# The y product over both float16 parts of q at once, and the biases in four column groups

### What does this kernel compute?

```python
xn = _ln(x, ln_w, ln_b)
q = softmax((xn @ Wq + bq).reshape(b, t, h, dh), axis=-1)
k = softmax((xn @ Wk + bk + (1.0 - src_mask) * -1e6).reshape(b, t, h, dh), axis=1)
v = ((xn @ Wv + bv) * src_mask).reshape(b, t, h, dh)
att = einsum('bnhd,bnhl->bhdl', k, v)          # one 64 x 64 matrix per item and head
y = einsum('bnhd,bhdl->bnhl', q, att)          # the y product
scale, shift = split((silu(emb) @ W_emb + b_emb)[:, None, :], 2, axis=2)
return x + silu(_ln(y, ln2_w, ln2_b) * (1 + scale) + shift) @ W_out + b_out
```

### What does the change do?

For the y product, q's two parts are now laid out by heads: 64 channels of hi and 64 of lo of one head make 128 stationary rows. att_twice holds each head's 64 x 64 matrix in both halves of the partitions, once as hi and once as lo, so one head takes two matmuls of 64 columns over 128 rows, and the lo with lo term, left out before, is now in. ScalarE copies the parts across the halves, and the y product waits for these copies too.

The three biases are no longer made with ln_b widened to 128 columns (v and q) or with single columns (k): each block of 128 rows of the weights goes to a column group of 32 columns of its own, ScalarE copies the four partial rows to SBUF, and a second small matmul with a matrix whose rows 0, 32, 64 and 96 are ones adds them up. The opening is also put in another order on every engine: the lo parts of wk are made on GpSimd and no longer on VectorE, v_scaling has fewer small steps, VectorE takes the statistics of item 2 after the y products of item 0, item 2's x is turned after item 1's q, and a quarter of item 2's k products moves ahead of item 1's last y product.

```diff
         kT = sb("kT", [P, NF, S])
         kq_split = sb("kq_split", [P, NF, 2, S], F16)
-        k_split, q_split = kq_split, kq_split
+        k_split, q_split = kq_split, kq_split[:].rearrange("p t a (h d) -> p t (a h d)", d=DH).rearrange("p t (h a d) -> p t h a d", h=H, a=2)
         k = sb("k", [P, NF, 2, NT, P], F16)
         q = sb("q", [P, NT, D])
-        qT = sb("qT", [P, NT, 2, NF, P], F16)
+        qT = sb("qT", [P, NT, H, P], F16)
         v = sb("v", [P, NT, D])
         v_split = sb("v_split", [P, NT, 2, D], F16)
         att_sum, att = sb("att_sum", [P, NF, DH]), sb("att", [P, NF, DH])
-        att_hi, att_lo = sb("att_hi", [P, NF, P], F16), sb("att_lo", [P, NF, P], F16)
+        att_twice = sb("att_twice", [P, 2, NF, 2, DH], F16)
         yhat = sb("yhat", [P, NT, D])
         h = sb("h", [P, NT, D])
...
         cond_half = sb("cond_half", [P, NE * B])
         cond_silu = sb("cond_silu", [P, NE, 2, B])
-        lnb_wide = sb("lnb_wide", [P, NF, P])
+        lnb_cols = sb("lnb_cols", [P, NF, P // NF])
+        quarters = sb("quarters", [P, P])
         bq_all, bv_all, bo_all = sb("bq_all", [P, D]), sb("bv_all", [P, D]), sb("bo_all", [P, D])
         ones_row = sb("ones_row", [1, P])
         bk_col, bk_shift = sb("bk_col", [P, NF]), sb("bk_shift", [P, NF])
...
         LOW, HIGH = (bank[1], bank[2], bank[3], bank[0]), (bank[4], bank[5], bank[6], bank[7])
-        ATT_BANK, SIDE_BANK, COND_BANK, BK_BANK = bank[0], bank[7], bank[4], bank[5]
+        ATT_BANK, SIDE_BANK, COND_BANK, BK_BANK = bank[0], bank[7], bank[4], bank[7]
+        PART_BANK = {"k": bank[7], "v": bank[4], "q": bank[5]}
+        PART_ROWS = {"k": mod_all[:, 0, :], "v": mod_all[:, 1, :], "q": mod_all[:, 0, :]}
         EMB_BANK, BQ_BANK = bank[1], bank[2]
         TOP_BANK = {"k": bank[6], "v": bank[6], "q": bank[6], "mod": bank[3]}
...
                 else:
                     sync.wait_ge(emb_done, 1)
                 sync.wait_ge(qlo_ready, NT * i + t + 1)
-                turn(qT, q_split, t, q_turned[t])
+                sync.dma_start_transpose(qT[:, t], q_split[:, t].rearrange("p h a d -> p (h a d)")).then_inc(q_turned[t], 16)
             def turn_h(j, t):
                 if j:
...
                     nc.gpsimd.tensor_tensor(xin[:, n % NX, t, :], xin[:, n % NX, t, :], bo_all[:], ALU.add).then_inc(xres_ready, 1)
             rstd_of_x0(0)
+            nc.gpsimd.memset(quarters[:], 0.0).then_inc(quarters_clear, 1)
+            pool.wait_ge(quarters_clear, 1)
+            for b in range(NF):
+                nc.gpsimd.memset(quarters[b * P // NF:b * P // NF + 1, :], 1.0).then_inc(quarters_ready, 1)
+                pool.wait_ge(quarters_ready, b + 1)
             rstd_of_x0(1)
             def h_low(j, t):
...
             def q_low(i, t):
                 pool.wait_ge(qhi_ready, NT * i + t + 1)
-                nc.gpsimd.tensor_tensor(q_split[:, t, LO], q[:, t, :], q_split[:, t, HI], ALU.subtract).then_inc(qlo_ready, 1)
+                nc.gpsimd.tensor_tensor(q_split[:, t, :, LO, :], q[:, t, :].rearrange("p (h d) -> p h d", h=H), q_split[:, t, :, HI, :],
+                                        ALU.subtract).then_inc(qlo_ready, 1)
             def weight_low(m, raw, hi, lo, done):
                 n = WEIGHT_ORDER.index(m)
                 for f in range(NF):
                     pool.wait_ge(whi_ready, NF * n + f + 1)
-                    pool.wait_ge(wscaled_ready, NF * (n - 1) + f + 1)
+                    pool.wait_ge(wscaled_ready, NF * n + f + 1)
                     nc.gpsimd.tensor_tensor(lo[:, f, :], raw[:, f, :], hi[:, f, :], ALU.subtract).then_inc(done, 1)
             def x_low(n, t):
...
                 nc.gpsimd.tensor_tensor(x_split[:, t, LO], xhat[:, t, :], x_split[:, t, HI], ALU.subtract).then_inc(xplo_ready, 1)
             def first_body():
+                weight_low("k", wk_raw, wk_hi, wk_lo, wlo_ready)
                 weight_low("v", wv_scaled, wv_hi, wv_lo, wvqlo_ready)
-                for f in range(NF):
-                    k_low(0, f)
+                weight_low("q", wq_scaled, wq_hi, wq_lo, wvqlo_ready)
+                k_low(0, 0)
+                k_low(0, 1)
                 rstd_of_x(1)
-                weight_low("q", wq_scaled, wq_hi, wq_lo, wvqlo_ready)
+                k_low(0, 2)
+                k_low(0, 3)
                 for t in range(NT):
                     x_low(1, t)
                 for t in range(NT):
                     q_low(0, t)
+                weight_low("o", wo_raw, wo_hi, wo_lo, wolo_ready)
+                k_low(1, 0)
+                k_low(1, 1)
                 rstd_of_x(2)
+                k_low(1, 2)
+                rstd_of_y(slice(0, NT), NT, 0)
+                k_low(1, 3)
+                for t in range(NT):
+                    x_low(2, t)
                 pool.wait_ge(bias_loaded, 16 * 3)
                 residual(0)
-                for t in range(NT):
-                    x_low(2, t)
-                k_low(1, 0)
-                k_low(1, 1)
-                rstd_of_y(slice(0, NT), NT, 0)
-                k_low(1, 2)
-                k_low(1, 3)
-                weight_low("o", wo_raw, wo_hi, wo_lo, wolo_ready)
             def body(i):
                 if i > 1:
...
             nc.scalar.dma_start(mask_lines[:], mask_rows.rearrange("b (t p) -> (b t) p", p=P)).then_inc(rows_loaded, 16)
             nc.scalar.dma_start(cond_rows, cond).then_inc(cond_loaded, 16)
+            def bias_part(m):
+                act.wait_ge(part_done[m], 1)
+                if m == "q":
+                    act.wait_ge(bk_done, 1)
+                nc.scalar.activation(PART_ROWS[m], PART_BANK[m][:], ACT.Copy).then_inc(part_ready[m], 1)
             x_normalise(0, 0)
             x_normalise(0, 1)
+            act.wait_ge(par_ready, 1)
+            nc.scalar.activation(lnb_cols[:], par[:, ROW["ln_b"]:ROW["ln_b"] + NF].unsqueeze(2).to_broadcast([P, NF, P // NF]),
+                                 ACT.Copy).then_inc(lnb_ready, 1)
             x0_high(0)
             x0_high(1)
             cond_T = COND_BANK[:, 0:NE * B]
...
             x0_high(2)
             x0_high(3)
             weight_hi("k", wk_raw, wk_hi)
-            act.wait_ge(par_ready, 1)
-            nc.scalar.activation(lnb_wide[:], par[:, ROW["ln_b"]:ROW["ln_b"] + NF].unsqueeze(2).to_broadcast([P, NF, P]),
-                                 ACT.Copy).then_inc(lnb_ready, 1)
+            bias_part("k")
+            weight_scaled("k", wk_raw, wk_raw)
+            bias_part("v")
             mask_penalty(0)
-            for f in range(NF):
-                weight_hi("v", wv_raw, wv_hi, (f,))
-                weight_scaled("v", wv_raw, wv_scaled, (f,))
+            bias_part("q")
+            for m, raw, scaled, hi in (("v", wv_raw, wv_scaled, wv_hi), ("q", wq_raw, wq_scaled, wq_hi)):
+                for f in range(NF):
+                    weight_hi(m, raw, hi, (f,))
+                    weight_scaled(m, raw, scaled, (f,))
             def half_tanh(j, t):
                 if j == 0:
...
                 act.wait_ge(att_ready, i + 1)
                 for e in range(2):
                     lanes = slice(e * DH, (e + 1) * DH)
-                    nc.scalar.activation(att_hi[lanes, :, lanes], att[lanes, :, :], ACT.Copy).then_inc(atthi_ready, 1)
+                    nc.scalar.activation(att_twice[lanes, HI, :, e, :], att[lanes, :, :], ACT.Copy).then_inc(atthi_ready, 1)
+                for e in range(2):
+                    lanes, others = slice(e * DH, (e + 1) * DH), slice((1 - e) * DH, (2 - e) * DH)
+                    nc.scalar.activation(att_twice[others, HI, :, e, :], att[lanes, :, :], ACT.Copy).then_inc(attcross_ready, 1)
+            def att_low_across(i):
+                for e in range(2):
+                    lanes, others = slice(e * DH, (e + 1) * DH), slice((1 - e) * DH, (2 - e) * DH)
+                    act.wait_ge(attlo_ready, 2 * i + e + 1)
+                    nc.scalar.activation(att_twice[others, LO, :, e, :], att_twice[lanes, LO, :, e, :], ACT.Copy).then_inc(attcross_ready, 1)
             def x_split_high(n, t):
                 if n < B:
...
                 mask_penalty(1)
                 att_high(0)
                 q_exp_high(0, 3)
+                att_low_across(0)
                 weight_hi("o", wo_raw, wo_hi)
                 weight_scaled("o", wo_raw, wo_raw)
+                k_parts(1)
                 for t in range(NT):
                     x_split_high(2, t)
-                k_parts(1)
             def body(i):
                 if i == 1:
...
                 for t in range(3):
                     q_exp_high(i, t)
                 if i + 1 < B:
+                    q_exp_high(i, 3)
                     att_high(i)
-                    q_exp_high(i, 3)
                 else:
                     q_exp(i, 3)
                     att_high(i)
                     q_high(i, 3)
+                att_low_across(i)
                 if i + 1 < B:
                     mask_penalty(i + 1)
```

(175 more changed lines are left out.)

21 lines of the change are left out of this document (4 added, 17 removed).

### What did one profiled run look like?

The page is one execution under the profiler, slowest core; times in us unless marked ns, Lnnn a source line. Parts: engine busy times, 40 slices in busy tenths (PEclk is TensorE's granted clock), DMA queues, the critical chain, the costliest instruction groups (busy, mean ns, idle before and its releaser), DMA issues.

```text
span 800.1 us, 14183 instructions
## 1 busy us (share of the span) xinstructions
PE 772.9 (97%) x5017; PEld 392.0 (49%) x5017; DVE 717.5 (90%) x1392; ACT 494.1 (62%) x1168; POOL 399.8 (50%) x401
## 2 busy tenths in 40 slices
PE   6999789999999999999999999999999999999976
PEld 5445345454554545454454545445454544545442
DVE  5898999999899898989989898998989899998895
ACT  4568575585847567584746659474756847473651
POOL 1373955554536446453545546344555544454642
PEclk9999899999999999999999999999999999999989
DMA  9845866767667676757768675776868576483625
GB/s 321 289 87 125 180 108 176 135 164 162 122 169 156 173 141 154 163 122 175 146 172 158 164 142 142 154 152 170 153 165 145 151 157 128 119 164 88 132 53 159
DMA packets 292560, 122.75 MB, mean 153 GB/s; under 512 B 267820, under 2 KB 268536, under 8 KB 292488
## 3 DMA queue, kind: packets, MB, share of 16 engines
q1 hardware_dynamic: 292352, 121.74, 67.4%
q10 hardware_dynamic: 136, 0.10, 0.0%
HBM read 38.90 MB, written 16.84 MB: 70 GB/s over the span
## 4 chain that ended last, share of the span: by engine, by line
PE 81%; DVE 13%; ACT 2%; DMA 2%; issue 2%; POOL 1%; POOLq 0%; DVEq 0%; ACTq 0%; SPq 0%
PE bank L1214 74%; PE bank L1357 3%; DVE yhat L921 1%; DVE v_split L906 1%; PE bank L1291 1%; DMA hT<-xh_split 1%; DVE y_stats L981 1%; DVE yhat L976 1%; PE bank L1246 1%; DVE x_stats L723 1%; DVE yhat L914 1%; DVE kT L888 1%; DVE q_max L934 1%; DVE q L931 1%; DVE q_sum L940 1%
## 5 line engine op out<-in xcount | busy, mean ns | idle before, releaser
L1214 PE MATMUL bank<-wo_hi,hT 128*128 128x512 f16 x512 | 157.5, 383 | 5.9 <-DMA hT<-xh_split 4.9
L1214 PE MATMUL bank<-wv_hi,xT 128*128 128x512 f16 x512 | 156.5, 382 | 4.5 <-DVE yhat L976 4.5
L1214 PE MATMUL bank<-wq_hi,xT 128*128 128x512 f16 x512 | 155.1, 379 | 0.2 <-POOL wq_lo L427 0.2
L416 POOL TENSOR_TENSOR kq_split<-kT,kq_split 128x512 f16<-128x512 f32 x64 | 81.2, 1277 | 131.6 <-ACT kq_split L590 131.5
L603 ACT ACTIVATE q<-q,q_bias 128x64 f32<-128x64 f32 x512 | 128.7, 334 | 23.8 <-DVE q_bias L936 23.4
L1214 PE MATMUL bank<-xT,wk_hi 128*128 128x512 f16 x480 | 142.8, 379 | 0.0
L583 ACT ACTIVATE kT<-kT,k_bias 128x512 f32<-128x512 f32 x64 | 45.7, 714 | 155.9 <-DVE k_bias L897 155.9
L420 POOL TENSOR_TENSOR kq_split<-q,kq_split 128x512 f16<-128x512 f32 x64 | 74.3, 1160 | 117.4 <-ACT kq_split L607 117.4
L412 POOL TENSOR_TENSOR xh_split<-h,xh_split 128x512 f16<-128x512 f32 x63 | 79.1, 1265 | 57.8 <-ACT xh_split L578 57.8
L1214 PE MATMUL bank<-wv_lo,xT 128*128 128x512 f16 x256 | 98.0, 383 | 0.0
L1214 PE MATMUL bank<-wo_lo,hT 128*128 128x512 f16 x256 | 97.8, 382 | 0.0
(11 more groups left out here) (179 smaller groups left out, 1413.1 us busy)
## 6 DMA issues: line engine op xcount, KB each, us to landing
xin<-in_x SPq DMA_DIRECT2D x15, 1024.0 KB, 5.2
out<-xin SPq DMA_DIRECT2D x15, 1024.0 KB, 5.0
mod_all<-mod_rows_scratch SPq DMA_DIRECT2D x16, 512.0 KB, 4.2
mask_raw<-in_mask_BxSx_fk SPq DMA_DIRECT2D x16, 256.0 KB, 5.7
xin<-in_L_cond_W_emb SPq DMA_DIRECT2D x2, 1024.0 KB, 14.2
xin<-in_x SPq DMA_DIRECT2D x4, 256.0 KB, 4.0
h<-in_L_cond_Wk SPq DMA_DIRECT2D x4, 256.0 KB, 5.4
q<-in_L_cond_Wv SPq DMA_DIRECT2D x1, 1024.0 KB, 7.9
```

The costliest lines, as they stand in the source:

```text
L416: nc.gpsimd.tensor_tensor(k_split[:, f, LO], kT[:, f, :], k_split[:, f, HI], ALU.subtract).then_inc(klo_ready, 1)
L1214: last = nc.tensor.matmul(dst, left, right, start=(n == 0), stop=(n == len(pairs) - 1))
```

### How fast was the old version?

| | |
|---|---|
| median of 3 runs | 802.94 us (802.13 to 803.12) |
| the profiled execution | 801.88 us, span 800.1 us |
| TensorE (PE) busy | 772.9 us, 97% |
| VectorE (DVE) busy | 717.5 us, 90% |
| ScalarE (ACT) busy | 494.1 us, 62% |
| GpSimd (POOL) busy | 399.8 us, 50% |
| the chain that ended last | PE 81%, DVE 13% |
| from 80 to 100 us | PE busy 15.47 us, DVE 19.86 us, granted clock 0.83 |
| from 140 to 190 us | PE busy 49.42 us, DVE 46.77 us, granted clock 1.00 |
| from 750 to 800 us | PE busy 39.04 us, granted clock 0.93 |
| longest waits of PE after the opening | 4.5 us for yhat, 4.3 us for att_lo (both once), 4.9 us for hT (four times) |
| a copy of one half of att to att_hi (ACT) | 0.415 us median, two an item |

### Did it help?

The kernel needs nearly the same time, 0.14% more.

The new kernel takes 803.56 us (802.96 to 804.37, 20 runs) against 802.89 us (801.03 to 803.36, 20 runs) for the kernel before. The ratio is 1.0014, 95% interval 1.0008 to 1.0020: slower by 0.14%, where 786 us was forecast.

A forecast was written before the change was run, and what follows sets the result against it. The prediction took TensorE, busy 97% of the span, as the bound: 803 - 6 (start) - 11 (items) + 1 (last item's copies) = 787 us, perhaps 1 less from a smoother start; 786 us expected, between 778 and 795.

The forecast's parts named there:

- the y product: Each item: 64 matmuls of 64 columns at 31 ns, 2.0 us for 2.7, saving 0.7 us, 11 us over 16.
- TensorE's work: Whole kernel: about 8 us of TensorE go at the start, and 11 us over the 16 items.
- The feared case: Y product: full-width loads not hidden, 56 ns a matmul, 3.6 us an item, kernel near 811 us; chance of slower 0.06.
- The new bias work: Start: three parts 3 us, two row sums 0.9 us each, four k columns 0.45 us each.
- what the opening gives: Start: of about 8 us less TensorE work, 6 us counted, as TensorE waits and VectorE is full from 80 to 120 us.
- that VectorE keeps up: Middle items: VectorE busy some 45 of every 50 us, room for about 4 us an item, so TensorE savings show in full.
- the end: Last item: TensorE already waits for att_lo, so the added ScalarE copies across partitions cost about 1.3 us.
- the forecast 0.7: Each item: 0.7 us saved by the y product going from 2.7 to 2.0 us.

### Why was the prediction wrong?

The main cause: the change reorders the work around the attention so that GpSimd is at work while VectorE makes the two lo parts of att: on q's last tile during the first subtraction, on its additions to xin during the second. These 64 x 256 subtractions then take 1276 ns each in the mean instead of 414, 1.7 us more an item, and VectorE with ScalarE becomes the limit: the chain that ended last, 81% TensorE before, is 60% VectorE and 27% ScalarE. With nothing changed but that GpSimd starts the additions after the subtractions, the pair took 1.6 us instead of 2.6 and the kernel 791.6 us instead of 803.6, 10 us less than the kernel before. With nothing but the reordering in the kernel before, that kernel took 809.8 us instead of 802.1. The four copies across the halves that ScalarE has more are not the cause: the new kernel without them took 801.3 us, at the same 46.52 us an item. The gain in TensorE's work is real and was hidden behind this. The reordering can't simply be undone either: the new kernel with the old order took 805.5 us, since q's last tile then comes too late and TensorE waits for it in eight items.

**Right in size, in part by luck: the y product.** It was forecast that 64 matmuls of 64 columns keep the attention's pace of 31 ns, load included, so 2.0 us an item where 48 of 128 columns took 2.7 us. They take 2.03 us, 29 ns apart, and a full load takes 99 ns as before. The feared case, 56 ns each and 811 us, did not come. But the attention was no measure of this pace. Its matmuls have 128 columns and go in pairs, one of a pair for each 64 columns of the array (tile_position in the kernel). In the kernel before, from 253.13 us on, the two of a pair start 3 to 4 ns apart and the next pair 52 to 53 ns behind them. So a pair takes 56 ns, as long as one y matmul of 128 columns did, and the 31 ns are 1.98 us over 64 matmuls, two of which always run side by side. The forecast came out because the new matmul runs alone but has half the columns: 29 ns is about half of 56. That full-width loads hide behind 64 columns was shown by the new kernel alone. The Trainium skill, "TensorE: Matmul & The Clock Gate", section "Back-to-back issue gap", puts the isolated gap of a matmul of 1 to 64 columns at about 60 cycles, a floor near 25 ns; the measured 29 ns, with a load for each matmul, lies close to it.

**About right: TensorE's work.** 8 us fewer in the opening and 11 us over the items were forecast; TensorE's busy time fell by 18.7 us, from 772.9 to 754.2. The attention of item 1 starts 8.7 us earlier (101.18 for 109.85 us). The new bias work was counted a little low: the three parts at 1.0 us each took 1.94, 1.74 and 1.06 us, the two matmuls that add up a row 1.02 us each for 0.9, the four columns of k 0.95 us for 1.8; together 7.7 us for 6.6.

**A little too large: what the opening gives.** Of its 8 us 6 were booked, since VectorE is full there. At that point VectorE is indeed the later engine: its first step of y for item 1 is only 5.3 us earlier (122.75 for 128.08 us), and TensorE's lead at the attention of item 2 is 4.9 us (155.19 for 160.11).

**Wrong, and the step that decides: that VectorE keeps up because it is busy 45 of 50 us, which "leaves room for about 4 us an item".** Only part of its idle time was room. From 237.5 to 748 us of the kernel before, VectorE was idle for 46.7 us. Of these it waited for TensorE 19.8 us before the results of the output product, 1.8 us an item; 17.3 us were waits for ScalarE (13.4 for v's split, 3.9 for q's exponentials), which a faster TensorE doesn't give back, and most of the rest were short gaps between its instructions. Against these 1.8 us stand, in the new kernel, 1.7 us of stretched subtractions, 0.3 us more of idling before q's sums (8.7 for 5.0 us over 11 items) and 0.3 us before the subtractions (3.4 for 0.3 us). That is 2.3 us, 0.5 more than there was, and the distance between items did grow, by 0.4 us, from 46.13 to 46.5. Items that should have become 0.7 us shorter became 0.4 us longer. So the lead of 4.9 us at item 2 was down to 1.0 us at the last item (762.19 for 763.18).

**Wrong in what was looked at.** The forecast costed operations that the change adds, removes or widens, and put the reordering of neighbouring lines at nothing without a reason. Nothing in it asked which engine would be working beside a moved operation.

**Too small: the end.** About 1.3 us were booked for the last item's copies across the halves. From VectorE's att to the first y matmul it was 767.58 to 769.44, and is 767.70 to 771.51: 1.9 us more, since ScalarE makes q's last hi part (0.63 us) ahead of the lo copies. TensorE's lead of 1.0 us is lost on the way, as VectorE makes att 0.1 us later than before; so the first y matmul comes 2.1 us later and the span ends 1.5 us later.

**What the repaired kernel gives.** With GpSimd's additions moved, TensorE is busy for 498.5 of 500 us again, and an item takes 45.56 us, 0.57 us less than before, close to the forecast 0.7. The whole is 10.5 us below the kernel before where 17 were forecast; what is missing lies in the opening, where VectorE holds back part of TensorE's gain, in the end, and in 0.1 us an item. Its lead over the kernel before is 5.1 us at the attention of item 2 (155.06 for 160.11), 12.5 us at the last item's (750.72 for 763.18) and 10.2 us at the end of the span (789.9 for 800.1). What holds each part back was not tried apart.

### What carries over to other kernels?

Before a gain on the busiest engine is booked, ask of the next engine which of its waits are for the busiest one: only these are room, not all of its idle time. And treat the moving of an operation as a change in what runs beside it: a VectorE operation with two SBUF inputs that moves next to GpSimd work can triple, so look at the timeline of both engines at the new place. When GpSimd has time to spare, a wait that keeps the two apart can be the cheapest repair: here one line gave 12 us. A pace read from another product is only as good as the likeness of the two: compare the columns of one matmul, and whether two run side by side, before it is carried over.

### What did the runs show of the hardware?

A VectorE subtraction of 64 x 256 elements with two inputs in SBUF did not end before the GpSimd operation that was under way when it started. With GpSimd idle it takes 0.41 us. In the kernel where GpSimd's additions wait, one started at 257.05 us while a GpSimd tensor_tensor ran until 257.95; it took 1.17 us, until 0.28 us after GpSimd's end, and the one behind it, with GpSimd idle, its normal length. In the new kernel, where GpSimd works without a break, the first of a pair takes 1.17 us and the second 1.38 us, and each of the 27 that started beside a GpSimd operation ends 0.28 to 0.29 us after it. GpSimd pays too: an addition to xin that meets a subtraction takes 1.45 us instead of 1.28 in the median. The Trainium skill, "SBUF — State Buffer", section "Who interferes with whom", says that a VectorE instruction with two SBUF inputs contends with a GpSimd instruction that reads SBUF, and calls the ports that the two share an exclusive lock. The trace agrees: the small operation pays the rest of the large one, and at 257.05 us, with 0.90 us of GpSimd's left, it took 0.76 us on top of its 0.41. The same holds for 128 x 256 elements: in the new kernel the product that makes att takes 425 ns in the median and 1345 ns at most, at 61.30 us, when GpSimd runs from 61.22 to 62.37.

Operations next to it that read PSUM were not stretched: under GpSimd's additions to xin the products that read the y banks take 0.67 to 0.69 us before and after the change, as they do without them.
